# The comparison row of two sum passes moved to PSUM, with three banks of counts in place of four

### What does this kernel compute?

```python
# layer 0: the rows are scaled by node before and after the sum
agg = segment_sum(x[src] * norm[:, None], dst, num_segments=n)
# layer 3
agg = segment_sum(x[src] @ W_msg + b_msg, dst, num_segments=n)
```

### What does the change do?

The row 0 to 127 is copied once, as float32, into a bank of PSUM (`steps`). The comparisons that make `hot_lo` (before: with a bf16 row in SBUF) and `hot` (before: with a float32 row in SBUF) read it there. The eight banks of PSUM were all in use, so the counts get three in place of four.

```diff
-        lo_iota = sb("lo_iota", [P, P], BF16)
...
-        pc = [ctx.enter_context(nc.psum_tensor(f"pc{i}_{tag}", [P, 512], F32)) for i in range(BANKS)]
+        count_banks = BANKS - 1
+        pc = [ctx.enter_context(nc.psum_tensor(f"pc{i}_{tag}", [P, 512], F32)) for i in range(count_banks)]
...
+        steps = ctx.enter_context(nc.psum_tensor(f"steps_{tag}", [P, 512], F32))[:, 0:WIN]
...
-            nc.vector.tensor_copy(lo_iota[:, :], iota_i[:, 0:P])
+            nc.vector.tensor_copy(steps, core.iota[:, :])
...
-                        nc.vector.tensor_tensor(hot_lo[:, at:at + RUN, :], lo_iota[:, :].unsqueeze(1).broadcast_to([P, RUN, P]),
+                        nc.vector.tensor_tensor(hot_lo[:, at:at + RUN, :], steps.unsqueeze(1).broadcast_to([P, RUN, P]),
                                                 core.tile_lo[:, t:t + RUN].unsqueeze(2).broadcast_to([P, RUN, P]), ALU.is_equal)
...
-                nc.vector.tensor_tensor(hot[:, k % 2, :, :], core.iota[:, :].unsqueeze(1).broadcast_to([P, J, WIN]),
+                nc.vector.tensor_tensor(hot[:, k % 2, :, :], steps.unsqueeze(1).broadcast_to([P, J, WIN]),
                                         rel_g.unsqueeze(2).broadcast_to([P, J, WIN]), ALU.is_equal).then_inc(group_hot, 1)
...
-                if m >= BANKS:
-                    pe.wait_ge(slot_taken, m - BANKS + 1)
+                if m >= count_banks:
+                    pe.wait_ge(slot_taken, m - count_banks + 1)
```

More of the change, by code:

```diff
@@ L1703, in take_slot @@
                 nc.scalar.copy(counts[n % BUFFERS][:, :, i * NEAR:(i + 1) * NEAR].rearrange("p a (u d) -> p a u d", d=near),
-                               pc[order.slot_no[q] % BANKS][:, 0:keys].rearrange("p (u a d) -> p a u d", u=wide, d=near)).then_inc(slot_taken, 1)
+                               pc[order.slot_no[q] % count_banks][:, 0:keys].rearrange("p (u a d) -> p a u d", u=wide, d=near)).then_inc(slot_taken, 1)
             def take_applied(n):
@@ L1757, in find_turns @@
                 dve.wait_ge(offs_spread, START + 1)
-                link(nc.vector.tensor_copy(off[:, :], pc[BANKS - 1][:, 0:2]))
+                link(nc.vector.tensor_copy(off[:, :], pc[count_banks - 1][:, 0:2]))
                 win.wait(dve, 0)
@@ L1894, in count_slot @@
                     at = k // per * near_keys
-                    nc.tensor.matmul(pc[m % BANKS][:, at:at + near_keys], hot_lo[:, f % RING, :], hot_key[:, f % RING, 0:near_keys],
+                    nc.tensor.matmul(pc[m % count_banks][:, at:at + near_keys], hot_lo[:, f % RING, :], hot_key[:, f % RING, 0:near_keys],
                                      start=(k % per == 0), stop=(k % per == per - 1)).then_inc(tile_counted, 1)
@@ L1954, in _ @@
                 pe.wait_ge(offs_ready, START + 1)
-                nc.tensor.matmul(pc[BANKS - 1][:, 0:2], ones_row[0:1, :], num[0:1, 3:5], start=True, stop=True).then_inc(offs_spread, 1)
+                nc.tensor.matmul(pc[count_banks - 1][:, 0:2], ones_row[0:1, :], num[0:1, 3:5], start=True, stop=True).then_inc(offs_spread, 1)
             in_windows(pe, window)
```

### What did one profiled run look like?

The page is one execution under the profiler, slowest core; times in us unless marked ns, Lnnn a source line. Parts: engine busy times, 40 slices in busy tenths (PEclk is TensorE's granted clock), DMA queues, the critical chain, the costliest instruction groups (busy, mean ns, idle before and its releaser), DMA issues. The chain is left out here.

```text
span 6606.6 us, 95908 instructions
## 1 busy us (share of the span) xinstructions
PE 4609.4 (70%) x26265; PEld 3641.2 (55%) x26265; DVE 2838.3 (43%) x8881; ACT 2280.0 (35%) x5530; POOL 3808.0 (58%) x3904
## 2 busy tenths in 40 slices
PE   3488884567767767666567777777777777558886
PEld 2265553555655655555556666666666666435554
DVE  7886454233333323332354444444444444432114
ACT  3444444111112212122355555555555555320003
POOL 0377663666666656566356666666666666466663
PEclk6699996788888888887755555555555555579888
DMA  1233333211211112111222222222222222154442
GB/s 49 64 130 134 136 129 97 50 47 47 48 47 47 47 46 48 45 47 47 46 68 65 67 68 64 70 66 65 71 65 67 68 64 70 37 173 145 145 139 70
DMA packets 357095, 495.29 MB, mean 75 GB/s; under 512 B 198005, under 2 KB 256838, under 8 KB 345798
## 3 DMA queue, kind: packets, MB, share of 16 engines
q0 software_dynamic: 122368, 254.08, 15.3%
q1 hardware_dynamic: 232046, 237.13, 11.6%
q10 hardware_dynamic: 2400, 0.57, 0.0%
HBM read 400.97 MB, written 90.25 MB: 74 GB/s over the span
## 5 line engine op out<-in xcount | busy, mean ns | idle before, releaser
L3524 POOL DMA_INDIRECT rows_l<-table,idx_l x1568 | 1482.3, 945 | 955.2 <-issue 416.9
L3027 POOL DMA_INDIRECT rows_l<-table,idx_l x1344 | 1269.1, 944 | 831.5 <-issue 375.5
L1654 POOL DMA_INDIRECT rows_l<-table,row_idx x896 | 938.8, 1048 | 514.0 <-issue 251.5
L3801 PE MATMUL banks_l<-wrow_l,hot_l 128*128 128x136 f32 x3136 | 819.3, 442 | 125.1 <-issue 75.6
L3801 PEld LDWEIGHTS banks_l<-wrow_l,hot_l 128*128 128x128 f32 x3136 | 737.2, 332 | 235.4 <-issue 214.9
L3247 PE MATMUL ps_l<-hoty_l,rows_l 128*128 128x144 f32 x2688 | 501.5, 315 | 301.7 <-DMA rows_l<-table,idx_l 191.9
L3247 PEld LDWEIGHTS ps_l<-hoty_l,rows_l 128*128 128x128 f32 x2688 | 425.8, 207 | 508.3 <-DMA rows_l<-table,idx_l 291.1
L3263 PE MATMUL pm_l<-w_mix,agg_l 128*128 128x128 f32 x3024 | 498.3, 335 | 12.0 <-issue 11.7
L3865 ACT ACTIVATE apart_l<-iota,rel_s_l 128x128 bf16<-128x128 f32 x1568 | 497.3, 387 | 10.1
L3263 PEld LDWEIGHTS pm_l<-w_mix,agg_l 128*128 128x128 f32 x3024 | 483.7, 251 | 14.9 <-issue 14.7
L1909 PE MATMUL pa_l<-pieces_l,h_nodes 128*128 128x384 bf16 x2156 | 432.9, 337 | 55.4 <-issue 46.6
(11 more groups left out here) (604 smaller groups left out, 7813.5 us busy)
## 6 DMA issues: line engine op xcount, KB each, us to landing
eT_l<-in_edges_laid SPq DMA_DIRECT2D x196, 256.0 KB
rows_l<-table,idx_l POOLq DMA_INDIRECT x2912
counts_table<-x_nodes SPq DMA_DIRECT2D x22, 1568.0 KB
x_nodes<-counts_table SPq DMA_DIRECT2D x22, 1568.0 KB
counts_table<-h_nodes SPq DMA_DIRECT2D x21, 1568.0 KB
h_nodes<-counts_table SPq DMA_DIRECT2D x21, 1568.0 KB
rows_l<-table,row_idx POOLq DMA_INDIRECT x896
table<-h_nodes SPq DMA_DIRECT2D x21, 448.0 KB
```

Source lines behind the costliest of these rows:

```text
L1654: pool.indirect_dma_start(out=rows[:, slot, j, :], out_offset=None, in_=table, in_offset=bass.IndirectOffsetOnAxis(ap=what[:, j:j + 1], ax ...
L3027: pool.indirect_dma_start(out=rows[:, u, j, :], out_offset=None, in_=table, in_offset=bass.IndirectOffsetOnAxis(ap=idx[:, u, j:j + 1], axi ...
L3524: pool.indirect_dma_start(out=rows[:, u, j, :], out_offset=None, in_=table, in_offset=bass.IndirectOffsetOnAxis(ap=idx[:, u, j:j + 1], axi ...
L3801: last = nc.tensor.matmul(p_sum[:, 0:WROW], hot[:, s, j, :], wrow[:, s, j, :], start=(j == 0), stop=(j == J - 1))
```

### How fast was the old version?

| | before |
|---|---|
| median of three runs | 5526.2 us |
| lowest and highest | 5524.44 and 5531.98 us |
| span of the profiled execution | 6606.6 us |
| TensorE busy in that span | 4609.4 us (70%) |
| GpSimd busy | 3808.0 us (58%) |
| VectorE busy | 2838.3 us (43%) |
| ScalarE busy | 2280.0 us (35%) |

### What happened to the run time?

Faster: a run takes 0.52% less time than it did.

The changed kernel took 5497.91 us (median of five runs, 5497.29 to 5499.23) against 5526.2 us, which is a median of five runs too: a ratio of 0.9948, with a 95% interval of 0.9937 to 0.9959, so it is about 28 us faster.

The account below looks back on a forecast made before the run. TensorE was taken to set the pace over most of the first pass. Unchanged comparisons and last pass, plus some 4 us for the lost bank, took 5526 us to 5530 us, between 5506 and 5548 us.

Parts of the forecast that it names:

- The comparisons keep their lengths with the row in PSUM: First pass: the 288 and 112 comparisons should keep their 198.4 and 136.2 us, to within a few microseconds.
- TensorE sets the pace of the first pass; VectorE and GpSimd have slack: First pass, about 240 to 1080 us: VectorE waits 206.7 us and GpSimd 105.9 us for TensorE; VectorE leads only at its start.
- The last pass should stay: Last pass, about 5800 to 6480 us of the profiled span: counts only four batches, so no change was expected.
- The lost bank of counts costs 4 to 16 us: Where batches begin, TensorE may run one slot less ahead: 0.1 to 0.4 us more in some 40 batches, partly hidden.
- The way to the other side: Two-SBUF comparisons and GpSimd's gathers delay each other: 60 ns for each of 400, 24 us back, 5502 us; faster: chance 0.25.

### Why was the prediction wrong?

**What happened.** The kernel got 28 us faster because GpSimd's gathers got shorter, and the two passes, the last above all, had been waiting for the gathered rows. Gathers that began while VectorE compared two inputs that both lay in SBUF took longer: over the two passes a gather took 1054 ns on average, 965 ns once the row was read from PSUM, and 944 ns is the median of both. With the gathers left out of both kernels the changed one is no longer faster but 7.7 us slower. With the comparison of the gathered groups alone moved to PSUM the kernel already took 5504.94 us, and the last pass went from 564.3 us (three banks of counts, row in SBUF) to 540.8 us.

The kernel before was profiled twice: the first profile, ahead of the change, has a span of 6606.6 us, the second one of 5527.9 us, close to a timed run. A stretch of the first pass shows single gathers, in order of time (start us, us; other instructions left out). Kernel before, second profile:

```profile
699.48 0.94 POOL L1654 DMA_INDIRECT rows_l<-table,row_idx  x1 [0.30 <-issue]
...
700.41 0.69 DVE L1770 TENSOR_TENSOR hot_lo_l<-lo_iota_l,tile_lo 128x512 bf16<-128x512 bf16 x1 [1.42 <-PE pc_l L1895]
...
700.72 1.20 POOL L1654 DMA_INDIRECT rows_l<-table,row_idx  x1 [0.30 <-issue]
...
701.02 0.32 DVE L1772 TENSOR_SCALAR hot_key_l<-key_iota_l,key_l 128x392 bf16<-128x392 f16 x1
...
701.25 1.22 DVE L1780 TENSOR_TENSOR hot_l<-iota,rel_l 128x1024 f32<-128x1024 f32 x1
...
702.23 1.06 POOL L1654 DMA_INDIRECT rows_l<-table,row_idx  x1 [0.31 <-issue]
```

After:

```profile
703.02 0.69 DVE L1771 TENSOR_TENSOR hot_lo_l<-steps_l,tile_lo 128x512 bf16<-128x512 f32 x1 [1.47 <-PE pc_l L1896]
...
703.63 0.31 DVE L1773 TENSOR_SCALAR hot_key_l<-key_iota_l,key_l 128x392 bf16<-128x392 f16 x1
...
703.86 1.21 DVE L1781 TENSOR_TENSOR hot_l<-steps_l,rel_l 128x1024 f32<-128x1024 f32 x1
704.04 0.94 POOL L1655 DMA_INDIRECT rows_l<-table,row_idx  x1 [0.30 <-issue]
...
704.99 0.77 DVE L1773 TENSOR_SCALAR hot_key_l<-key_iota_l,key_l 128x392 bf16<-128x392 f16 x3
...
705.28 1.07 POOL L1655 DMA_INDIRECT rows_l<-table,row_idx  x1 [0.30 <-issue]
```

Before, the gathers that began during the two comparisons took 1.20 and 1.06 us, and each ended 0.82 us after its comparison did; the one ahead of them took 0.94 us. After, the gather that runs wholly inside the long comparison takes 0.94 us. The next gather of after, beside the comparisons of the keys that still read SBUF, took 1.07 us.

Counted over all 896 gathers of the two passes it is the same. In the second profile of the kernel before, the 110 that began during a long comparison took 1444 ns on average and ended, in the median, 817 ns after it; the 165 that began during a comparison of digits took 1117 ns; the 432 that began while VectorE ran nothing took 944 ns. After the change these are 103 with 944 ns, 150 with 964 ns and 404 with 944 ns.

The Trainium skill's page "SBUF — State Buffer", section "SBUF: two separate sides", says that VectorE and GpSimd share one pair of SBUF ports, which a VectorE instruction with two SBUF inputs holds against a GpSimd instruction that reads SBUF. The gathers take their row numbers from a tensor in SBUF (`row_idx`). By that rule an input in PSUM frees the pair, and the traces agree: the gathers that begin during a long comparison fall from 1444 to 944 ns, and all gathers together take 79.9 us less, an average of 0.2 us for each of the 400 comparisons.

Point by point:

- **The comparisons keep their lengths with the row in PSUM.** Right: 690 to 683 ns for the digits and 1218 to 1213 ns for the groups. The gain is not in the instructions that were edited.
- **TensorE sets the pace of the first pass; VectorE and GpSimd have slack.** This is the step that failed: GpSimd had hardly any. I read its slack from 105.9 us in which it waited for TensorE, in the first profile, whose span was 20% longer than a timed run. In the second profile of the same kernel that wait was 30.2 us, and between 560 and 880 us there was none: the gathers (248.5 us) and the issue time between them (72.2 us) filled these 320 us. That TensorE leads in that pass held more nearly: its row sums waited only 8.5 us for rows there, and the pass got 5.2 us shorter.
- **The last pass should stay.** Wrong, and the largest part of the miss: it gave 20.5 us. I looked there only for counts and banks, of which it has few, and not at its gathers, which with issue time fill 549 of its 560 us (422.4 and 126.4 us). TensorE waited 20.4 us for their rows, and 5.1 us after the change.
- **The lost bank of counts costs 4 to 16 us.** Right in size. With three banks and the row still in SBUF the kernel took a ratio of 1.0013, some 7 us more. With the gathers left out of both kernels, three banks and the row in PSUM cost 7.7 us, nearly all of it in the first pass. In the kernels with gathers, by one profiled execution each, three banks alone made the first pass 4.9 us and the last 4.4 us longer.
- **The way to the other side.** The rival that I named as the strongest, comparisons that hold up the gathers at 60 ns of kernel time for each of 400 comparisons (24 us), is the mechanism that ruled, and it should have had more of the chance: I said that it would go beyond what the rows show, but had not looked at the length of the gathers, which was 1048 ns in these passes against 945 ns elsewhere in the same profile. Its size was too small. From three banks with the row in SBUF to three banks with the row in PSUM the gathers lost 86.6 us (951.2 to 864.6 us), and by the ratios 1.0013 and 0.9948 some 36 us reached the end, 90 ns for each comparison. The rest did not, as TensorE limits the first pass once the gathers are a little shorter: it is then busy 157.8 us of 160, and with either comparison alone in PSUM that pass ends at about 923 us, as with both.

### What carries over to other kernels?

Where GpSimd issued gathers beside VectorE, the price of a VectorE instruction with two SBUF inputs was not only its own length. In such a kernel, look at the length of the gathers, least against mean, and try a constant input in PSUM if the mean stands above the least (here 940 and 1054 ns). Whether that pays is read from who waits for rows, pass by pass, in a profile whose span agrees with the timed run; where it does not, profile again before reading who is ahead. A bank of PSUM taken from a ring of four cost some 7 us here. The groups' comparison moved alone paid for it, with 5504.94 us; the digits' comparison moved alone only made up for it, with a ratio of 0.9993 (0.9983 to 1.0002).

### What did the runs show of the hardware?

- For the two comparisons of this change the collision is one-sided in the rows. The long comparison took 1218 ns beside the gathers and 1217 ns with the gathers left out, that of the digits 690 and 687 ns. The comparisons of the keys, which read SBUF in every kernel, were longer beside the gathers: 327 and 291 ns (392 and 196 elements, second profile), against 315 and 269 ns without. Whether a comparison also starts later is not shown.
- Which of the two starts first matters. A gather that began during a long comparison ended, in the median, 817 ns after it, as said above. Of the 16 gathers that began up to 0.3 us ahead of one, 14 kept 940 to 948 ns. In the last pass of the kernel before, this gather began just before a comparison with two SBUF inputs and kept its length (timeline, second profile):

```profile
5102.56 0.94 POOL L1654 DMA_INDIRECT rows_l<-table,row_idx  x1 [0.30 <-issue]
5102.62 1.22 DVE L1780 TENSOR_TENSOR hot_l<-iota,rel_l 128x1024 f32<-128x1024 f32 x1
```

  The section of the Trainium skill's page "SBUF — State Buffer" named above has the later one blocked for the whole instruction. The gathers that begin second agree with that. This comparison, which began second, does not: the two overlapped for 0.88 us, and neither was longer.
- One profile of the same program had a span of 6606.6 us and a mean granted clock of 0.704 of full speed, the next 5527.9 us and 0.795. The two comparisons of this change agreed between the profiles within 1 ns, but another comparison of 512 elements (the one that counts degrees) went from 685 to 703 ns. Who waited for whom differed far more: GpSimd for TensorE 105.9 against 30.2 us in the first pass, and 95.9 against 0.3 us in the last. What made the first profile so long is not shown.
